# Fused attention and router layer: units in an order that alternates two batches, weights split over more units, every unit on the crossbar

## The diff under test

1. Units 0 to 31 go through batches 0 and 1 by groups of four heads (later groups differ a little); batches 2 and 3 follow as before. The tokens of batch 1 are made ready at the start, those of batches 2 and 3 around units 23 to 32, and two PSUM banks hold the two open output sums.
2. The weights' halves (query and key, value and output) are split one or two in a unit up to unit 22: the high part by ACT and the low part by DVE, and five of the 32 halves by POOL with ACT. Heads 8 to 15 are loaded in units 3 to 10, each behind that unit's DMA transpose in the same queue.
3. The probabilities of units 0 to 61 take the crossbar.
4. The first norm and the residual become one DVE operation, x_mid = attn * rstd + x, without the norm's shift; the shift is one number for each token, which the next norm removes by itself, and which is put into the last output.
5. Tiles 0 to 3 are finished from units 27, 29, 36 and 43, instead of 16, 24, 32 and 40; the first exponential of a unit starts when its own half of the scores is negated.

```diff
-CROSSBAR = range(15, 62)
-LATER = HEADS
-X_TILE_AT = {2 * i - 3: i for i in range(2, TILES)}
-FINISH_FROM = {0: 16, 1: 24, 2: 32, 3: 40, 4: 48, 5: 50}
+ORDER = ([(b, h) for first in (0, 4) for b in (0, 1) for h in range(first, first + 4)]
+         + [(0, h) for h in range(8, 12)] + [(1, h) for h in range(8, 10)]
+         + [(0, h) for h in range(12, 16)] + [(1, h) for h in range(10, 16)]
+         + [(b, h) for b in (2, 3) for h in range(HEADS)])
+CROSSBAR = range(UNITS - 2)
+FINISH_FROM = {0: 27, 1: 29, 2: 36, 3: 43, 4: 48, 5: 50}
 INSIDE = len(FINISH_FROM)
 TURN_MID, TURN_CHOSEN, STORE = 6, 10, 16
+COPY_AT = {ORDER.index((b, HEADS - 1)) + 3: b for b in range(B - 1)}
+TOKENS_FROM = {2: 23, 3: 27}
+ROUTER_AT = 24
+QK, VO = (0, VW), (VW, WCOLS)
+POOL_WEIGHTS = ((1, VO), (2, QK), (2, VO), (13, VO), (15, VO))
+FIRST_WEIGHTS = ((0, QK), (1, QK), (0, VO), (3, QK), (3, VO))
+WEIGHTS_AT = {2: ((4, VO),), 3: ((5, VO), (4, QK)), 4: ((5, QK),), 5: ((6, VO),), 6: ((6, QK),), 7: ((7, VO),),
+              8: ((7, QK),), 9: ((8, VO),), 10: ((8, QK),), 11: ((9, VO),), 12: ((9, QK),), 13: ((10, VO),),
+              14: ((10, QK),), 15: ((11, VO),), 16: ((11, QK),), 17: ((12, VO),), 18: ((12, QK),),
+              19: ((13, QK),), 20: ((14, QK),), 21: ((14, VO),), 22: ((15, QK),)}
+VECTOR_WEIGHTS = FIRST_WEIGHTS + tuple(one for U in WEIGHTS_AT for one in WEIGHTS_AT[U])
+LOAD_AT = {h - STAGE + 3: h for h in range(STAGE, HEADS)}
...
-    return U % HEADS
+    return ORDER[U][1]
...
+    return ORDER[U][0]
...
-        pT_ps = pb("pT_ps")
         z_ps = pb("z_ps")
-        o_ps = pb("o_ps")
+        o_ps = [pb("o_ps0"), pb("o_ps1")]
...
+        def weights_waited(engine, head, part):
+            if (head, part) in POOL_WEIGHTS:
+                engine.wait_ge(weights_low_by_pool, POOL_WEIGHTS.index((head, part)) + 1)
+            else:
+                done = [h for h, kind in VECTOR_WEIGHTS if kind == part]
+                engine.wait_ge(qk_weights_split if part == QK else vo_weights_split, done.index(head) + 1)
...
+            load_weights(0)
+            load_weights(1)
+            load_tokens(1)
+            for head in range(2, STAGE):
+                load_weights(head)
+            load_tokens(2)
+            load_tokens(3)
+            sp.dma_start(rw_sb[:, :, :], router_w).then_inc(small_loaded, 16)
+            sp.dma_start(rb_sb[:, :], router_b).then_inc(small_loaded, 16)
+            sp.dma_start(eb_sb[0:EXPERTS, :], expert_b).then_inc(small_loaded, 16)
+            sp.dma_start(eb_sb[EXPERTS:2 * EXPERTS, :], expert_b).then_inc(small_loaded, 16)
+            for U in range(UNITS):
...
+                if U in LOAD_AT:
+                    weights_waited(sp, LOAD_AT[U] - STAGE, QK)
+                    weights_waited(sp, LOAD_AT[U] - STAGE, VO)
+                    load_weights(LOAD_AT[U])
...
+                if step == "attn shift":
+                    _, mv, _, rstd = norm_of[f"attn{lane}"]
+                    pool.wait_ge(rstd_of["attn"], e + 1)
+                    nc.gpsimd.tensor_scalar(attn_shift[lane][:, :], mv[:, 0:1], rstd[:, 0:1], 1.0,
+                                            ALU.mult, ALU.mult).then_inc(attn_shift_ready, 1)
...
-            def weights(h):
-                if EARLY <= h < HEADS:
-                    pool.wait_ge(w_loaded[h], 16)
-                    nc.gpsimd.tensor_scalar(w_raw[:, h % STAGE, VW:WCOLS], w_raw[:, h % STAGE, VW:WCOLS], W_SCALE,
-                                            1.0, ALU.mult, ALU.mult).then_inc(vo_weights_scaled, 1)
-                    nc.gpsimd.tensor_scalar(w_hi[:, h, 0:VW], w_raw[:, h % STAGE, 0:VW], W_SCALE, 1.0,
-                                            ALU.mult, ALU.mult).then_inc(w_hi_by_pool, 1)
-            def vo_low(h):
-                if EARLY <= h < HEADS:
-                    pool.wait_ge(vo_weights_high, h + 1 - EARLY)
-                    nc.gpsimd.tensor_tensor(w_lo[:, h, VW:WCOLS], w_raw[:, h % STAGE, VW:WCOLS],
-                                            w_hi[:, h, VW:WCOLS], ALU.subtract).then_inc(vo_weights_low, 1)
+            STEPS = {2: ("attn rstd",), 3: ("attn shift",), 4: ("mid rstd",), 5: ("h high",),
+                     9: ("mix eps", "chosen high"), 13: ("mix rstd",), 14: ("norm mix",), 15: ("output",)}
+            def scale_weights(n):
+                head, (first, end) = POOL_WEIGHTS[n]
+                pool.wait_ge(w_loaded[head], 16)
+                nc.gpsimd.tensor_scalar(w_raw[:, head % STAGE, first:end], w_raw[:, head % STAGE, first:end],
+                                        W_SCALE, 1.0, ALU.mult, ALU.mult).then_inc(weights_scaled, 1)
+            def weights_low(n):
+                head, (first, end) = POOL_WEIGHTS[n]
+                pool.wait_ge(w_hi_for_pool, n + 1)
+                nc.gpsimd.tensor_tensor(w_lo[:, head, first:end], w_raw[:, head % STAGE, first:end],
+                                        w_hi[:, head, first:end], ALU.subtract).then_inc(weights_low_by_pool, 1)
...
+            for U in range(2, UNITS + 1):
+                if U < UNITS:
+                    normalise_probs(U)
+                if U == 16:
+                    scale_weights(3)
+                if U == 17:
+                    scale_weights(4)
+                if U == 18:
+                    weights_low(3)
+                if U == 19:
+                    weights_low(4)
...
+            for U in range(1, UNITS - 1):
                 sums_high(U - 2)
-                pT_high(U)
-                exponentials(U + 1)
+                if U in COPY_AT:
+                    copy_attention(COPY_AT[U])
+                if U % 2 == 0 and U < UNITS - 2:
+                    values_high(U // 2)
+                for b in token_steps(5, U):
+                    tokens_high(b)
+                first_exponentials(U + 1)
                 queries_keys_high(U + 2)
-                if U - 3 in X_TILE_AT:
-                    tokens_high(X_TILE_AT[U - 3])
-                if U % 2:
-                    values_high((U + 1) // 2)
-                vo_high(U + 5)
-            experts_to_high()
-            for U in range(LATER, UNITS - 1):
-                sums_high(U - 2)
-                if U > HEADS and U % HEADS == 2:
-                    copy_attention(U // HEADS - 1)
-                if LATER < U < UNITS - 2 and U % 2 == 0:
-                    values_high(U // 2)
-                queries_keys_high(U + 2)
-                exponentials(U + 1)
+                second_exponentials(U + 1)
                 if U == UNITS - 2:
                     values_high(U // 2)
                 pT_high(U)
+                for head, part in WEIGHTS_AT.get(U + 1, ()):
+                    weights_high(head, part)
+                if U == 17:
+                    scaled_weights_high(3)
+                if U == 18:
+                    scaled_weights_high(4)
...
+                if step == "residual":
+                    dve.wait_ge(rstd_of["attn"], e + 1)
+                    if e >= len(lanes):
+                        dve.wait_ge(out_ready, e - len(lanes) + 1)
+                    nc.vector.scalar_tensor_tensor(out=x_mid[lane][:, :], in0=attention(e),
+                                                   scalar=norm_of[f"attn{lane}"][3][:, 0:1], in1=x_sb[:, e, :],
+                                                   op0=ALU.mult, op1=ALU.add).then_inc(mid_ready, 1)
...
+                                                   neg_max[:, s, 0:1]).then_inc(first_neg_ready, 1)
...
+            for U in range(1, UNITS - 1):
+                invert_sums(U)
                 for e, step in finish_steps(STEPS_AT_START, U):
                     finish(e, step)
                 sums_low(U - 2)
                 negate_scores(U + 1)
-                if U == LATER:
-                    values_low(U // 2)
-                if U == LATER + 1:
+                if U == 1:
+                    values_low(0)
+                    tokens_low(1)
+                if U % 2 == 0:
+                    for head, part in WEIGHTS_AT.get(U, ()):
+                        weights_low(head, part)
...
-                    if 0 < U < CROSSBAR[0]:
-                        pe.wait_ge(pT_split, tensor_count(U) - 1)
...
+            tokens_turn(1)
             for U in range(1, UNITS - 1):
                 scores(U + 1)
-                if U < LATER:
-                    turn_probs(U)
                 project_qk(U + 2)
                 if U == UNITS - 2:
                     project_v(UNITS // 2 - 1, 0)
                 add_head(U - 2)
+                if U == 1:
+                    project_v(1, 0)
                 if U < UNITS - 4:
                     project_v(U // 2 + 1, U % 2)
                 if U == UNITS - 2:
                     project_v(UNITS // 2 - 1, 1)
-                if U >= LATER:
                     turn_probs(U)
-                if U - 2 in X_TILE_AT:
-                    tokens_turn(X_TILE_AT[U - 2])
-                if U == HEADS - 1:
+                for b in token_steps(4, U):
```

(149 more changed lines are left out.)

162 lines of the change are left out of this document (55 added, 107 removed).

## The program it belongs to

```python
q, k, v = (einsum('bsd,hed->bhse', layernorm(x), W) for W in (W_Q, W_K, W_V))
scores = where(causal, -1e9, einsum('bhse,bhme->bhsm', q, k) / sqrt(128))
z = einsum('bhsm,bhme->bhse', softmax(scores), v)
x = x + layernorm(einsum('bhse,hde->bsd', z, W_O))
flat = layernorm(x)
s = softmax(flat @ router_weight.T + router_bias)
top_w, top_i = top_k(s, 8)
out = flat * sum(top_w) + einsum('tk,tkh->th', top_w, expert_bias[top_i])
x = x + layernorm(out)
```

## Where the time went without the edit

| | before |
|---|---|
| median of 3 runs | 279.37 us (279.29 to 279.5) |
| the profiled execution | 278.44 us, span 276.6 us |
| PE busy | 258.2 us (93%) |
| DVE busy | 207.3 us (75%) |
| POOL busy | 198.3 us (72%) |
| ACT busy | 162.1 us (59%) |
| granted TensorE clock, mean | 0.996 |

### Profiler output for the unedited kernel

The page is one execution under the profiler, slowest core; times in us unless marked ns, Lnnn a source line. Parts: engine busy times, 40 slices in busy tenths (PEclk is TensorE's granted clock), DMA queues, the critical chain, the costliest instruction groups (busy, mean ns, idle before and its releaser), DMA issues.

```text
span 276.6 us, 7203 instructions
## 1 busy us (share of the span) xinstructions
PE 258.2 (93%) x2499; PEld 227.8 (82%) x2499; DVE 207.3 (75%) x701; ACT 162.1 (59%) x487; POOL 198.3 (72%) x377
## 2 busy tenths in 40 slices
PE   7878999999999999979999999999999999999781
PEld 6766988898989998969899898988799887988660
DVE  4889999998767774767767776768567896777685
ACT  3876877785756565635666554665456565555320
POOL 4299999975155876576968888587858899766362
PEclk9999999999999999999999999999999999999998
DMA  7995400000012323152332333231333324432001
GB/s 251 400 388 209 155 2 2 0 2 0 4 31 56 59 58 70 37 65 60 64 83 43 59 77 78 53 67 36 72 79 62 60 47 78 81 65 57 21 20 38
DMA packets 46867, 21.40 MB, mean 77 GB/s; under 512 B 42480, under 2 KB 44784, under 8 KB 46832
## 3 DMA queue, kind: packets, MB, share of 16 engines
q1 hardware_dynamic: 46832, 20.95, 30.5%
HBM read 9.67 MB, written 1.05 MB: 39 GB/s over the span
## 4 chain that ended last, share of the span: by engine, by line
PE 42%; POOL 27%; issue 10%; DVE 10%; DMA 6%; ACT 3%; POOLq 0%; SPq 0%; DVEq 0%
PE qk_ps L1010 13%; PE v_ps L1028 7%; PE o_ps L1065 7%; DMA pT<-probs 5%; POOL expos L456 5%; POOL probs L465 5%; PE z_ps L1047 4%; POOL expos L454 4%; PE s_ps L983 4%; POOL probs L463 3%; POOL w_lo L446 2%; PE s_ps L980 2%; PE z_ps L1051 2%; POOL w_hi L440 2%; POOL w_raw L438 2%
## 5 line engine op out<-in xcount | busy, mean ns | idle before, releaser
L556 ACT ACTIVATE qk_hi<-qk_ps 128x512 f16<-128x512 f32 x63 | 37.3, 593 | 54.5 <-PE qk_ps L1010 54.5
L1010 PE MATMUL qk_ps<-xT_hi,w_hi 128*128 128x256 f16 x252 | 61.9, 273 | 0.6 <-DVE xT_lo L646 0.6
L802 DVE SCALAR_TENSOR_TENSOR qk_lo<-qk_ps,qk_hi 128x512 f16<-128x512 f32 x63 | 43.4, 689 | 25.3 <-ACT qk_hi L556 24.4
L1010 PE MATMUL qk_ps<-xT_lo,w_hi 128*128 128x256 f16 x252 | 61.9, 273 | 0.0
L454 POOL TENSOR_SCALAR expos<-expos,inv_sum 128x128 f32<-128x128 f32 x63 | 25.6, 406 | 43.3 <-DVE inv_sum L817 42.3
L1010 PE MATMUL qk_ps<-xT_hi,w_lo 128*128 128x256 f16 x252 | 48.1, 273 | 0.0
L465 POOL TENSOR_TENSOR probs<-expos,probs 128x384 f16<-128x384 f32 x47 | 42.9, 913 | 4.0
L809 DVE SCALAR_TENSOR_TENSOR z_lo<-z_ps,z_hi 128x256 f16<-128x256 f32 x63 | 26.5, 420 | 16.6 <-ACT z_hi L569 15.8
L569 ACT ACTIVATE z_hi<-z_ps 128x256 f16<-128x256 f32 x63 | 24.1, 382 | 22.7 <-PE z_ps L1051 22.2
L1065 PE MATMUL o_ps<-w_hi,z_hi 128*128 128x256 f16 x112 | 30.6, 273 | 2.5 <-DVE z_lo L809 2.5
L1028 PE MATMUL v_ps<-w_hi,xT_hi 128*128 128x256 f16 x128 | 31.4, 273 | 0.4 <-DVE w_lo L632 0.4
(11 more groups left out here) (186 smaller groups left out, 717.5 us busy)
## 6 DMA issues: line engine op xcount, KB each, us to landing
w_raw<-in_weights_dram SPq DMA_DIRECT2D x16, 512.0 KB, 6.1
out_dram<-out_sb SPq DMA_DIRECT2D x8, 128.0 KB, 2.0
x_sb<-in_x_dram SPq DMA_DIRECT2D x3, 256.0 KB, 8.4
pT<-probs SPq DMA_TRANSPOSE x47, 2.8
x_sb<-in_x_dram SPq DMA_DIRECT2D x2, 128.0 KB, 2.1
eb_sb<-in_expert_b_dram SPq DMA_DIRECT2D x2, 64.0 KB, 8.5
hT<-h_parts SPq DMA_TRANSPOSE x6, 2.4
partsT<-chosen_parts SPq DMA_TRANSPOSE x6, 2.3
```

The costliest lines, as they stand in the source:

```text
L556: nc.scalar.activation(qk_hi[:, U % 2, :], qk_bank(U)[:, :], ACT.Copy, scale=QKV_DOWN).then_inc(qk_hi_done, 1)
L802: nc.vector.scalar_tensor_tensor(out=qk_lo[:, U % 2, :], in0=qk_bank(U)[:, :], scalar=QKV_DOWN, in1=qk_hi[:, U % 2, :], op0=ALU.mult, op1= ...
L1010: last = nc.tensor.matmul(qk_bank(U)[:, part * SEQ:(part + 1) * SEQ], w[i][:, h, base + c * P:base + (c + 1) * P], xT[j][:, c, b * SEQ:(b ...
```

## Expected

In the first 16 units PE, DVE and POOL were nearly full; afterwards PE alone. From 279.4 us, 7.7 and 1.5 us off early, about 2 us given back, 0.3 us off for residual and tail: 271.9 us, range 267.5 to 276.5.

## On the chip

Change in run time: -1.1%.

The changed kernel takes 276.59 us in the median (274.59 to 276.98, 4 runs) against 279.41 us for the kernel before it: ratio 0.9885, 95% interval 0.9837 to 0.9932. That is 2.8 us faster where 7.5 us were forecast, just outside the range.

What follows compares the result with a forecast made beforehand.

Steps and rivals of the forecast that it cites:

- the early gain: Units 2 to 15: 14 x 0.55 = 7.7 us off, plus 1.5 us for units 2 and 3 and the start.
- the old pace: Kernel before, early units: 4.25 us each, read from units 4 to 7; units 2 and 3 took 4.85 us.
- The new pace: Units 2 to 15 of the changed kernel: about 3.7 us a unit, with PE alone full at 3.55 us.
- The start: Start of the kernel: part of 1.5 us saved, together with 2 x 0.6 us for units 2 and 3.
- the early units were held up by GpSimd, VectorE and TensorE together: First 16 units: PE, DVE and POOL nearly full (9.87, 9.57 and 8.65 of 10 us), the chain through POOL.
- The saving on TensorE: Early units: the crossbar takes PE's three transposes away, 5.1 / 10 = 0.51 us a unit.
- the two savings that the prediction named: Early units: PE's three transposes, 0.51 us a unit, and most of POOL's weight work, low part 1.40 us a head.
- Give back about 2 us: Lost to splitting in units 16 to 22, 512 KB loads ahead of crossbar transposes, and tiles finished closer together: about 2 us.
- The tail: End of the kernel: the tail and the one-operation residual together save perhaps 0.3 us.
- The strongest other side: DVE order and queued transposes keep early units at 4.2 us, units 16 to 22 lose 0.6 each: 283 us; slower, chance 0.10.

Runs made afterwards that it cites:

- two other kernels with the steps in the same place: The changed kernel without loads and splitting of heads 8 to 15, 272.35 us; the changed kernel with units 2 to 14 turned on TensorE again, 276.72 us.
- the kernel without the late tokens: The changed kernel without making the tokens of batches 2 and 3 ready (norm, turning, splitting): 272.17 us, ratio 0.9754.

## Afterwards

### Why the prediction was right in direction and wrong in size

The forecast was 7.5 us less, 271.9 us; measured were 2.8 us less, 1.15% (0.7 to 1.6%), 276.59 us. The main cause is the early gain, put at 9.2 us (14 units at 0.55 us less, and 1.5 us for units 2 and 3 and the start) and measured as 5.7 us by unit 14 (z_lo, written once a unit, at 81.35 us before and 75.62 us after). The step that failed first is the old pace: 4.25 us a unit, read from units 4 to 7, was taken for all units up to 15. Units 4 to 7 were that slow, but units 8 to 15 took 4.02 us each (52.73 to 84.86 us), and units 2 to 15 together 57.8 us (27.06 to 84.86) where the forecast's terms amount to 60.7 us. So 2.9 us of the saving were not there to be had. The new pace adds 1.6 us: 53.4 us after (25.83 to 79.23) against 14 x 3.7 = 51.8 us. The start gave 1.2 us, about 0.9 us more than forecast.

The second cause is the later stretch. About 2 us were to be given back; between units 16 and 56 the traces give back 3.8 us (151.25 us before, 155.08 us after). The sum had left out the token steps of batches 2 and 3, moved from the early units to units 23 to 32: with them left out of both kernels the stretch takes 151.5 and 150.9 us, so that only 0.65 us of the 3.8 us are left. Not all of that is theirs: 1.3 us are a wait for one late crossbar transpose at unit 43, which two other kernels with the steps in the same place do not have there.

- That the early units were held up by GpSimd, VectorE and TensorE together, and that relieving them helps, was right. From 50 to 60 us GpSimd's busy time fell from 8.65 to 5.20 us and VectorE's from 9.57 to 7.04 us. Between units 1 and 14 a unit took 4.18 us before (27.06 to 81.35 us) and 3.83 us after (25.83 to 75.62 us).
- The saving on TensorE was mis-sized. The prediction put a unit's three transposes at 5.1 / 10 = 0.51 us, from the busy time of their group, in support of its new pace. A transpose is under way for 278 ns, but in a full stretch the next starts about 109 ns after it; a chain shows three in 0.33 us, and with the probabilities of units 2 to 14 turned on TensorE again the early units ran at 3.94 instead of 3.61 us. The busy time of a group counts the tail of the last one, during which other matmuls run. The Trainium skill, "Perfetto Trace Analysis", section "Identifying the Most-Contended Engine", says that the busy share of matmuls is not a good measure of how close a kernel is to its peak, because pipelined instructions look smaller in the trace. Here too busy time misleads, but the other way: 0.51 us by busy time is more than the 0.33 us by starts.
- The early pace, forecast at 3.7 us, came to 3.81 us over units 2 to 15. Most of these units ran at 3.61 us (75.62 to 79.23 us), TensorE's own time for 36 matmuls, where the prediction had counted 3.55 us; what is on top of that is nearly all in three waits, of 0.55, 0.99 and 0.99 us, for crossbar transposes that were late. The prediction had loads ahead of the transposes in its sum, within 2 us for three causes. Without the loads of heads 8 to 15, unit 14 came 2.3 us sooner, the waits shrank from 2.5 to 0.6 us, and the kernel took 275.1 us. But in the kernel without the late tokens, whose program is the same up to unit 23, loads included, the trace has early waits of 1.0 us only, so the loads' share lies between 0.6 and 2.3 us. A cause that the prediction did not have is likelier for the late landings themselves: all 51 transposes, in eight traces, that took 4.0 us or more to land had a packet of the DMA queue q8 ("instruction") moving beside them, with loads near or not. No run tested it.
- The crossbar for the early units was one of the two savings that the prediction named. With the probabilities of units 2 to 14 turned on TensorE again unit 14 came at 77.75 us, so that 3.6 us of the early lead of 5.7 us do not need the crossbar; and the kernel took 276.7 us, against 276.6 us. By the traces the other 2.1 us are mostly lost again at unit 43, where the changed kernel's trace waits 1.3 us for a late transpose. What the 3.6 us are, spreading the weights or the new order and start, no run took apart; that the spreading is the larger part is argued and not shown.
- The term left out, the tokens of batches 2 and 3: turned early, they shared the slow units; moved late, they bring 8 transposes of 0.109 us to a stretch in which TensorE had been nearly full, and they meet the finishing of tiles 0 and 1 on VectorE, where at 137.41 us three operations, 2.2 us from first start to last end, stand ahead of the scores' operand. Left out, they are worth 3.7 us in the changed kernel and 1.9 us in the one before by the medians; counted in their own units alone, 2.2 and 1.4 us. That the late place is dearer is likely and not proven, since the intervals of the two prices overlap.
- "Give back about 2 us" for later splitting, loads and closer finishing was too little. The new finishing positions alone made the kernel before 0.9 us slower (0.16 to 0.50%). With the splitting of heads 8 to 15 left out as well as their loads, the changed kernel took another 2.0 us less (0.8 to 3.2 us), none of it in the early units and, in the traces, 1.15 us of it at unit 43, so this price is not the splitting's alone. These prices do not add up to a bill, since a late transpose that one trace has another has not.
- The tail gave nothing. From the last z_lo to the end it was 15.6 us before (261.01 to 276.6) and 15.5 us after (259.07 to 274.6), not 0.3 us less; the one-operation residual does not show in it.
- The strongest other side, early units as slow as before and 283 us, did not come: VectorE was at 7 of 10 us there, not full.

What stays open: whether the q8 packets are what makes transposes late, how much of the loads' price is theirs alone, and which part of the change makes the 3.6 us of early gain that need no crossbar.

### What to carry to other kernels

Before a saving for each unit is multiplied, read the old pace over all the units that it is multiplied by, and not over the slowest few. Price work on TensorE by the distance between starts (a chain's "x3" piece, or instructions in a full stretch), never by the busy time of its group. When work is moved out of a slow stage, put it into the sum at its new place: ask which engine is full there and which other steps fall into the same units. Price a short, urgent transfer by its landing time beside everything else that moves, and by its worst as well as its median: here 2.8 us in the median and 4.9 us at worst, and the longest waits were for the late ones. Before a wait is put down to the change at hand, look for the same wait in another trace of the same program part.

### What the runs showed of the hardware

- An fp32 transpose of 128x128 on TensorE takes the time of an fp16 matmul of 256 columns: three take 0.33 us in a full stretch (aux_ps, with the early units turned on TensorE), like three of the matmuls for values.
- A crossbar transpose of one unit lands in 2.8 us in the median; where 512 KB loads share its queue it is 3.4 us. The worst was 4.92 us behind a load that went out 2 us sooner, but 4.83 us came with no load of weights near, and in the kernel before 4.87 us.
- Landings of 4.0 us and more come only together with a packet of the queue q8, of the kind "instruction" (51 of 51 in eight traces, 19 or 20 packets in a span, of 0.02 MB each). The traces show that the two come together; no run separated them.
- The Trainium skill, "DMA: Bandwidth & Descriptors", section "Issuing engines are not separate DMA queues", says that all transfers run on the same 16 DMA engines and interleave, whichever engine issues them, so by it another queue would not by itself keep loads out of the way; no run here tried one.
